# Patch embedding and first norms in a two-layer vision tower on one core: room for every input tile, norms by groups of tiles, and another place for a weight split

## Chip, cores and metric

One core of a Trainium2 chip runs the whole forward pass as one program. The metric is device time in microseconds (us). The engines are TensorE (PE; its weight loads are PEld), VectorE (DVE), ScalarE (ACT), GpSimd (POOL) and SyncE (SP), which only issues transfers. Each engine works through its own instructions in the order in which they are written; semaphores order the engines against each other.

## The reference, cut to what matters

```python
x5 = concatenate([x] + shifts(x), -1)          # 32 images of 96x96x3, five shifted copies
tokens = patchify(x5, 16)                       # 32*36 tokens of 3840 features
ln = (tokens - mean) * rsqrt(var + 1e-3) * gamma + beta
h = ln @ W + b                                  # 1152 tokens of 192
h = h + attention0(layernorm(h))                # 12 heads of 16
h = h + moe0(layernorm(h))                      # 16 experts, top 2, and 2 shared experts
h = h + attention1(layernorm(h))                # 12 heads of 64
h = h + moe1(layernorm(h))                      # 8 experts, top 2
```

## The kernel before

The 1152 tokens are held as 11 tiles (`NT`) of 108 tokens (three images). The five shifts are folded into the weights: `weff` (121 taps x 8 chunks x 193 columns) is summed by ACT (line 1110) and DVE (line 1425) from `w5`, whose four pieces of 0.9 MB SP loads first.

**Patch tiles.** Each tile of the input (`xcol`, 408 KB) is loaded by SP (`load_tile`, line 453) into one of two buffers in the tile `shared`; SP waits until PE has done the tile that held the buffer before. PE multiplies it with `weff` (line 673, 16 matrix instructions). Beside it ACT squares the tile (line 1122), DVE sums the squares (line 1444), and PE brings that sum over the partitions (line 676). ACT copies the result to `h` and the two moments to `tst` (lines 1115 and 1116). `alternating` writes the first three tiles out and runs the rest as a loop.

**Norms.** After the last tile PE makes the column sums of `weff` (line 680) and spreads the constant row (line 683). Then DVE, for all 11 tiles at once, turns moments into an inverse root (lines 1465 to 1470; ACT gives the first root, line 1128, and `inverse_root` refines it), scales `h` in two passes (lines 1473 and 1477), and runs the first layer norm: `bn_stats` (line 1490), `bn_aggr` (1493), a second inverse root, and `xn` (line 1498). PE transposes `xn` in `turn` (line 701), with four banks of PSUM; ACT evacuates to `xh` (line 1135) and DVE the remainder to `xl` (line 1503). Attention waits for all 11 tiles.

**POOL.** It fetches the weights of attention 0 when input tile 1 has landed (line 544), the router's weights, and the output weights `wo` and `bo` of attention 1; it splits the weights of attention 0 and of the routers in high and low halves (`split`, lines 556 to 560). When all patch tiles are done it splits the first shared expert's three pieces in the same way into `wah`, `wal`, which lie in `shared`, and then issues 11 transfers that zero the slots in DRAM (line 575).

**Attention 0** goes group by group (one group is one tile of tokens). PE's order for a group is: scores of the next group, queries and keys of the one after, a transpose of the row maxima (line 757), shifted scores, values, and the product with the probabilities. DVE takes the maxima straight from PSUM (line 1542); its order is context, maxima, splitting of the probabilities, of queries and keys, of values, then adding the context to `h` and its statistics (line 1518). ACT ends each group with the two exponentials (line 1166).

Of the kernel before, what the change touches and what calls it, by code (L numbers as in the profile page):

```python
# [133 lines left out]
def program(nc, const, xcol, w5, gamma5, beta5, tok_b, a0_w, a1_w, a1_wo, a1_bo, gate0, gate1,  # L134
# [7 lines left out]
    def sems(name, n):  # L142
# [33 lines left out]
    xc = shared[:TP, 0:2 * TAP_CHUNKS * G].rearrange("p (s c t) -> p s c t", s=2, c=TAP_CHUNKS)  # L176
    xsq = shared[:TP, 2 * TAP_CHUNKS * G:4 * TAP_CHUNKS * G].rearrange("p (s c t) -> p s c t", s=2, c=TAP_CHUNKS)
# [50 lines left out]
           for s in range(2)]  # L228
# [50 lines left out]
    wt_out = sb("wt_out", [G, 2, TB[1]])  # L279
    xn_rows = slots_dram[SLOTS0:SLOTS0 + ROWS, :]  # L280
# [12 lines left out]
    s_att_split, s_gate_split, s_shared_split, s_high = (sem("s_att_split"), sem("s_gate_split"),  # L293
                                                         sem("s_shared_split"), sem("s_high"))
    s_const_set, s_zfill, s_setup, s_weff = sem("s_const_set"), sem("s_zfill"), sem("s_setup"), sem("s_weff")
    s_const_ps, s_crow, s_crep = sem("s_const_ps"), sem("s_crow"), sem("s_crep")
    t_in, t_sq, t_red, t_mm, t_h = sems("t_in", 2), sems("t_sq", 2), sems("t_red", 2), sems("t_mm", 2), sems("t_h", 2)
# [22 lines left out]
    def alternating(eng, first, count, step):  # L320

        while first < 3:
            step(first, first % 2, first // 2)
            first, count = first + 1, count - 1
        if count // 2:
            with eng.Fori(0, count // 2) as i:
                for j in (first, first + 1):
                    step(2 * i + j, j % 2, i + j // 2)  # L330
        if count % 2:
            last = first + count - 1
            step(last, last % 2, last // 2)
# [95 lines left out]
    TURN = ((KD, KD), (128, HALF), (128, HALF), (128, HALF))  # L429

# [7 lines left out]
    with block:  # L438

        @block.sync  # L440
        def _(sp):
# [9 lines left out]
            def load_tile(t, s, k):  # L451
                sp.wait_ge(t_mm[s], k)
                sp.dma_start(xc[:, s, :, :], xcol[bass.ds(t, 1)].rearrange("a p c t -> (a p) c t")
                             ).then_inc(t_in[s], 16)
# [81 lines left out]
        def _(pool):  # L536
# [6 lines left out]
            pool.wait_ge(t_in[1], 16)  # L543
# [3 lines left out]
            pool.dma_start(wo[:, :, :], a1_wo).then_inc(s_wo, 16)  # L547
            pool.dma_start(bo[:, :], a1_bo).then_inc(s_wo, 16)
# [20 lines left out]
            for s in range(2):  # L569
                pool.wait_ge(t_mm[s], (NT + 1 - s) // 2)  # L570
            for p in range(PIECES):
                pool.wait_ge(s_shared_in[p], 32)
                split(wah[0][:, p, :], wal[0][:, p, :], wraw[:, p, :], s_shared_split)
            for lo in range(0, SLOTS, FILL_ROWS):
                pool.dma_start(slots_dram[lo:lo + FILL_ROWS, :].rearrange("(p r) n -> p (r n)", r=6), zero[:, :]
                               ).then_inc(s_zfill, 16)

# [75 lines left out]
        def _(pe):  # L653

            pe.wait_ge(s_beta, 16)
            n = 0
            for c in range(TAP_CHUNKS):
                if c % 2 == 0:
                    pe.wait_ge(s_w5[c // 2], 16)
                for g in range(5):  # L660
                    mm = nc.tensor.matmul(ps[:1, 5, 0:D], b5_sb[:, c, g:g + 1], w5_sb[:, c, g, :],
                                          start=n == 0, stop=n == 5 * TAP_CHUNKS - 1)
                    n += 1
            mm.then_inc(s_const_ps, 1)
            pe.wait_ge(s_const, 16)
            pe.wait_ge(s_weff, 1)


            def tile(t, s, k):
                pe.wait_ge(t_in[s], 16 * (k + 1))  # L670
                pe.wait_ge(t_h[s], k)
                for c in range(TAP_CHUNKS):
                    nc.tensor.matmul(ps[:G, s, 0:D + 1], xc[:, s, c, :], weff[:, c, :],  # L673
                                     start=c == 0, stop=c == TAP_CHUNKS - 1)
                pe.wait_ge(t_red[s], k + 1)
                nc.tensor.matmul(ps[:G, s, D + 1:D + 2], xss[:, s, :], cst[:TP, C_COUNT:C_COUNT + 1],
                                 start=True, stop=True).then_inc(t_mm[s], 1)
            alternating(pe, 0, NT, tile)
            for c in range(TAP_CHUNKS):
                nc.tensor.matmul(ps[:G, 4, 0:D], ones[:TP, :G], weff[:, c, 0:D],  # L680
                                 start=c == 0, stop=c == TAP_CHUNKS - 1)
            pe.wait_ge(s_crow, 1)
            nc.tensor.matmul(ps[:G, 6, 0:D], ones[:1, :G], crow[:, :], start=True, stop=True).then_inc(s_crep, 1)
            pe.wait_ge(t_h[0], (NT + 1) // 2)
            pe.wait_ge(t_h[1], NT // 2)
# [7 lines left out]
            def turn(i):  # L693

                for t in range(NT):
                    pe.wait_ge(n_xn, NT * i + t + 1)
                    if t >= 4:
                        pe.wait_ge(n_xt, NT * i + t - 3)
                    w, step = TURN[i]
                    for c in range(2):  # L700
                        mm = nc.tensor.transpose(ps[:w, t % 4, c * G:(c + 1) * G],  # L701
                                                 xn[:, t, c * step:c * step + w], ident[:G, :G])
                    mm.then_inc(n_tp, 1)
                pe.wait_ge(n_xt, NT * (i + 1))
# [391 lines left out]
            for l in range(2):  # L1096
                turn(2 * l)
                (attention0, attention1)[l]()
                turn(2 * l + 1)
                experts(l)  # L1100
# [3 lines left out]
        def _(act):  # L1104
# [8 lines left out]
            def take_tile(t, s, k):  # L1113
                act.wait_ge(t_mm[s], k + 1)
                nc.scalar.copy(h[:, bass.ds(t, 1), :].rearrange("p a n -> p (a n)"), ps[:G, s, 0:D])
                nc.scalar.copy(tst[:, bass.ds(t, 1), :].rearrange("p a n -> p (a n)"), ps[:G, s, D:D + 2]
                               ).then_inc(t_h[s], 1)

            def square(t, s, k):
                act.wait_ge(t_in[s], 16 * (k + 1))  # L1120
                act.wait_ge(t_red[s], k)
                nc.scalar.activation(xsq[:, s, :, :], xc[:, s, :, :], ACT.Square).then_inc(t_sq[s], 1)
                take_tile(t, s, k)
            alternating(act, 0, NT, square)

            def root(n):
                act.wait_ge(s_var, n)
                nc.scalar.activation(rstd[:, :], rinv[:, :], ACT.Sqrt).then_inc(s_root, 1)
            root(1)

            def evacuate_turned(i):
                for t in range(NT):
# [3 lines left out]
                                  ps[:w, t % 4, 0:2 * G].rearrange("p (c t) -> p c t", c=2), X_SCALE  # L1136
                                  ).then_inc(n_xh, 1)

# [6 lines left out]
            def attention0():  # L1145
# [32 lines left out]
                for g in range(-1, NT):  # L1178
# [216 lines left out]
            for l in range(2):  # L1395
                root(2 * l + 2)
                evacuate_turned(2 * l)
                (attention0, attention1)[l]()
                root(2 * l + 3)
# [5 lines left out]
        def _(dve):  # L1405
# [14 lines left out]
            for c in range(0, TAP_CHUNKS, 2):  # L1420
                dve.wait_ge(s_w5[c // 2], 16)
                dve.wait_ge(s_fold, c + 2)
                for g in range(1, 5):
# [4 lines left out]
                    link(op)  # L1428
# [12 lines left out]
            def tile(t, s, k):  # L1441
                dve.wait_ge(t_sq[s], k + 1)
                dve.wait_ge(t_mm[s], k)
                nc.vector.tensor_reduce(xss[:, s, :], xsq[:, s, :, :].rearrange("p c t -> p t c"), AX.X, ALU.add
# [602 lines left out]
```

## Time and profile before

| | |
|---|---|
| runs timed | 829.76, 832.74, 834.77 us; median 832.74 us |
| the profiled execution | 836.89 us, of which 835.1 us lie between its first and last instruction |
| PE, DVE, ACT, POOL busy | 677.1, 490.4, 331.6, 172.6 us |
| patch tiles on PE | from 33.7 to about 77.7 us |
| column sums, norms, transposes | to 110.4 us |
| attention 0 | from 110.4 to about 185 us |

Times in the trace count from the span's start. Engine shares are means over stages with quite different limits, so each stage is read by itself: which engine is busy in it, and what the others wait for.

### The profile page before, as it was taken

Reading aid. Unit: us, or ns where it says so; the run is one execution under the profiler, and the core shown is the slowest. Engines: PE = TensorE matmul, PEld = TensorE weight load, DVE = VectorE, ACT = ScalarE, POOL = GpSimd, SP = SyncE. Lnnn points to the kernel's source line nnn. Section 1 sums busy time; section 2 is a strip of 40 time slices with the busy share of each in tenths; the row PEclk is TensorE's granted clock in tenths of the full one; section 3 lists DMA queues with packets and bytes.
Section 4 is the critical chain, followed back from the end, with each engine's and each line's share of the span. In section 5 each row is a group of like instructions: output and inputs, shape, how many; then the busy total and the mean of one; then the engine's idle time right before and its main releaser. Section 6 shows DMA issues by size and latency. Waiting matters only on the chain. (4 is left out here: it accounts for less than half of the span.)

```text
span 835.1 us, 20335 instructions
## 1 busy us (share of the span) xinstructions
PE 677.1 (81%) x8001; PEld 569.9 (68%) x8001; DVE 490.4 (59%) x1070; ACT 331.6 (40%) x658; POOL 172.6 (21%) x172
## 2 busy tenths in 40 slices
PE   4687069995879889999999856899998633899992
PEld 1476059985556689999986645888887533577772
DVE  2444947886463455555533455877787555778760
ACT  1133045654212354454431113554444301777761
POOL 3342600000046000000007300000000004267754
PEclk9999569995689999999999995999999655999997
DMA  6636520003032467887852100000000104666623
GB/s 162 180 110 145 205 108 4 4 4 85 1 86 61 120 192 225 228 240 222 223 162 58 32 1 1 7 10 6 10 10 10 49 6 134 183 153 172 174 44 66
DMA packets 38366, 81.24 MB, mean 97 GB/s; under 512 B 7767, under 2 KB 19279, under 8 KB 38278
## 3 DMA queue, kind: packets, MB, share of 16 engines
q1 hardware_dynamic: 28902, 64.21, 28.0%
q0 software_dynamic: 9392, 16.02, 7.3%
q8 instruction: 52, 0.85, 0.4%
q14 instruction: 20, 0.16, 0.1%
HBM read 65.75 MB, written 15.32 MB: 97 GB/s over the span
## 5 line engine op out<-in xcount | busy, mean ns | idle before, releaser
L1483 DVE SCALAR_TENSOR_TENSOR shared<-wraw,shared 128x768 f16<-128x768 f32 x75 | 71.5, 955 | 12.7 <-ACT shared L1143 11.6
L1143 ACT ACTIVATE shared<-wraw 128x768 f16<-128x768 f32 x75 | 62.6, 837 | 17.4 <-DMA wraw<-e_wa 17.0
L1023 PE MATMUL ps<-wd,hb 128*96 128x192 f32 x384 | 66.2, 329 | 0.7 <-ACT ysb L1310 0.7
L1023 PEld LDWEIGHTS ps<-wd,hb 128*96 128x96 f32 x384 | 61.1, 163 | 3.4 <-issue 3.4
L593 POOL DMA_INDIRECT big<-slots,slot_i x22 | 21.8, 989 | 177.2 <-SPq L526 170.8
L584 POOL DMA_INDIRECT slots<-xn,slot_i x22 | 23.8, 1082 | 146.7 <-DVE slot_i L1762 140.3
L701 PE MATMUL ps<-cst,xn 108*128 108x108 f32 (+1 forms) x88 | 18.0, 389 | 44.2 <-DVE xn L1498 38.1
L607 POOL COPY tok_in<-tok_of 108x3 uint32<-108x3 uint32 (+1 forms) x9 | 5.7, 631 | 228.5 <-DVE tok_of L1803 228.5
L1275 ACT ACTIVATE silu<-ps 128x432 f32<-128x432 f32 (+1 forms) x36 | 17.9, 501 | 86.1 <-PE ps L408 81.6
L965 PE MATMUL ps<-wd,big 128*108 128x192 f32 x264 | 44.4, 328 | 8.5 <-DVE big L1835 8.5
L631 POOL DMA_INDIRECT slots<-work,tok_out x24 | 43.5, 1815 | 35.2 <-issue 22.4
L965 PEld LDWEIGHTS ps<-wd,big 128*108 128x108 f32 x264 | 42.5, 173 | 11.1 <-DVE big L1835 11.1
L701 PEld LDWEIGHTS ps<-cst,xn 108*128 108x128 f32 (+1 forms) x88 | 14.1, 208 | 47.9 <-issue 39.9
L1895 DVE SCALAR_TENSOR_TENSOR hb<-ps,silu 128x384 f32<-128x384 f32 x48 | 26.6, 554 | 33.0 <-ACT silu L1304 33.0
L397 PE MATMUL ps<-xgh,shared 128*128 128x192 f16 x192 | 41.2, 254 | 2.2 <-DVE shared L1483 2.2
L1835 DVE SCALAR_TENSOR_TENSOR big<-ps,silu 128x432 f32<-128x432 f32 (+1 forms) x36 | 19.6, 568 | 37.4 <-ACT silu L1275 36.6
L400 PE MATMUL ps<-xgh,shared 128*128 128x192 f16 x192 | 41.0, 253 | 0.0
L690 PE MATMUL ps<-big 128*108 128x192 f16 x432 | 40.2, 248 | 0.6 <-ACT work L1349 0.6
L673 PE MATMUL ps<-weff,shared 121*108 121x193 f32 x176 | 33.1, 342 | 8.9 <-DMA shared<-xcol 8.0
L690 PEld LDWEIGHTS ps<-big 128*108 128x108 f16 x432 | 35.8, 128 | 6.4 <-issue 5.6
L1304 ACT ACTIVATE silu<-ps 128x384 f32<-128x384 f32 x48 | 23.4, 488 | 40.4 <-PE ps L408 40.4
L673 PEld LDWEIGHTS ps<-weff,shared 121*108 121x108 f32 x176 | 29.4, 179 | 10.1 <-DMA shared<-xcol 5.7
(302 smaller groups left out, 2247.3 us busy)
## 6 DMA issues: line engine op xcount, KB each, us to landing
wraw<-e_wa SPq DMA_DIRECT2D x48, 288.0 KB, 3.3
wd<-e_wd SPq DMA_DIRECT2D x24, 576.0 KB, 5.7
wraw<-e_wa SPq DMA_DIRECT2D x48, 192.0 KB, 3.6
slots<-zero POOLq DMA_DIRECT2D x11, 576.0 KB, 8.3
wraw<-e_wa SPq DMA_DIRECT2D x48, 96.0 KB, 3.3
shared<-xcol SPq DMA_DIRECT2D x11, 408.4 KB
big<-w SPq DMA_DIRECT2D x4, 907.5 KB
xg<-slots SPq DMA_DIRECT2D x16, 144.0 KB, 5.0
```

Of the source, the lines that this page charges most:

```text
L397: nc.tensor.matmul(outs[0], left[a][:, 0, :], right[b][:, 0, :], start=start and n == 0, stop=False, skip_group_check=True)
L400: nc.tensor.matmul(outs[1], left[a][:, 1, :], right[b][:, 1, :], start=start and n == 0, stop=False, skip_group_check=True)
L584: nc.gpsimd.indirect_dma_start(out=slots_dram, out_offset=bass.IndirectOffsetOnAxis(ap=slot_i[:rows, k, t:t + 1], axis=0), in_=xn[:rows, t ...
L631: nc.gpsimd.indirect_dma_start(out=slots_dram, element_offset=(SLOTS0 + ROWS) * D, out_offset=bass.IndirectOffsetOnAxis(ap=tok_out[:, s, j ...
L673: nc.tensor.matmul(ps[:G, s, 0:D + 1], xc[:, s, c, :], weff[:, c, :], start=c == 0, stop=c == TAP_CHUNKS - 1)
L690: mm = nc.tensor.matmul(out, left[a], right[b], start=start and n == 0, stop=stop and n == 2)
L701: mm = nc.tensor.transpose(ps[:w, t % 4, c * G:(c + 1) * G], xn[:, t, c * step:c * step + w], ident[:G, :G])
L965: mm = nc.tensor.matmul(ps[:G, 6 + ny % 2, 0:D], hsh[:, q, j * G:(j + 1) * G], wd[:, 0, q, :], start=q == 0, stop=q == HC - 1)
L1023: mm = nc.tensor.matmul(ps[:BT[l], 7, j * D:(j + 1) * D], hb[:, s, o:o + BT[l]], wd[:, s, q, :], start=q == 0, stop=q == HC - 1)
L1143: nc.scalar.mul(wah[s][:, p, :], wraw[:, p, :], W_SCALE).then_inc(B[l]["wh"], 1)
L1483: nc.vector.scalar_tensor_tensor(out=wal[s][:, p, :], in0=wraw[:, p, :], scalar=W_SCALE, in1=wah[s][:, p, :], op0=ALU.mult, op1=ALU.subtra ...
L1895: nc.vector.scalar_tensor_tensor(out=hb[:, s, 2 * third * BLOCK[l]:2 * (third + 1) * BLOCK[l]], in0=ps[:, 2 * third + 1, 0:2 * BLOCK[l]], ...
```

## The change

Every input tile gets a place of its own: seven in `shared`, three in `work`, one in `hb`; the squares go to `wd`. SP issues a tile as soon as the fourth tile before it has landed, without waiting for PE. The loops are written out. The column sums and the constant row move before and just behind the first patch tile. The token norm and the first layer norm are done in three groups of 4, 4 and 3 tiles, placed between the sums of squares on DVE; the transposes of the first group stand behind tile 8 on PE, with two banks of PSUM (2 and 3) for this turn. POOL no longer splits the shared expert: ACT makes the high half (as in line 1143) and DVE the low half (as in line 1483) of one piece at the end of groups 2, 4 and 6 of attention 0. The loads of `wo` and `bo` move behind the zeroing transfers, and that of the shared expert's down weights waits for the last sum of squares.

```diff
-            alternating(sp, 0, NT, load_tile)
+            for t in range(NT):
+                if t >= 4:
+                    sp.wait_ge(*landed(t - 4))
+                sp.dma_start(xc(t), xcol[t]).then_inc(t_in[t % 4], 16)
             for p in range(PIECES):
                 load_piece(sp, p, (0, sh_wa), s_shared_in[p])
+            sp.wait_ge(t_red, NT)
             sp.dma_start(wd[:, 0, :, :]...)
...
@@ gpsimd
-            for p in range(PIECES):
-                pool.wait_ge(s_shared_in[p], 32)
-                split(wah[0][:, p, :], wal[0][:, p, :], wraw[:, p, :], s_shared_split)
...
@@ tensor
+            for t in range(NT):
+                tile(t)
+                if t == 0:
+                    pe.wait_ge(s_crow, 1)
+                    nc.tensor.matmul(ps[:G, 6, 0:D], ones[:1, :G], crow[:, :], ...).then_inc(s_crep, 1)
+                if t == 8:
+                    turn(0, GROUPS[0])
+            turn(0, GROUPS[1])
+            turn(0, GROUPS[2])
...
@@ scalar
+            square(0)
+            for t in range(NT):
+                if t < NT - 1:
+                    square(t + 1)
+                take_tile(t)
+                if t == 4:
+                    root(1, GROUPS[0])
+                if t == 6:
+                    root(2, GROUPS[0])
+                if t == 8:
+                    root(3, GROUPS[1])
+                    evacuate_turned(0, GROUPS[0])
+                if t == 9:
+                    root(4, GROUPS[1])
+            root(5, GROUPS[2])
+            evacuate_turned(0, GROUPS[1])
+            root(6, GROUPS[2])
+            evacuate_turned(0, GROUPS[2])
...
@@ vector
+            for t in range(3):
+                sum_squares(t)
+            dve.wait_ge(s_crep, 2)
+            nc.vector.tensor_copy(cs_sb[:, 0, :], ps[:G, 4, 0:D])
+            link(nc.vector.tensor_copy(cs_sb[:, 1, :], ps[:G, 6, 0:D]))
+            for t in range(3, 6):
+                sum_squares(t)
+            finish_tiles(GROUPS[0], 1)
+            for t in (6, 7):
+                sum_squares(t)
+            normalise(0, 2, GROUPS[0])
+            sum_squares(8)
+            finish_tiles(GROUPS[1], 3)
+            sum_squares(9)
+            split_turned(0, GROUPS[0])
+            sum_squares(10)
+            normalise(0, 4, GROUPS[1])
+            finish_tiles(GROUPS[2], 5)
+            split_turned(0, GROUPS[1])
+            normalise(0, 6, GROUPS[2])
+            split_turned(0, GROUPS[2])
...
@@ attention0, end of group g, scalar and vector
+                    if g in SPLIT_AT:
+                        p = SPLIT_AT.index(g)
+                        act.wait_ge(s_shared_in[p], 32)
+                        nc.scalar.mul(wah[0][:, p, :], wraw[:, p, :], W_SCALE).then_inc(s_shared_hi, 1)
+                    if g in SPLIT_AT:
+                        p = SPLIT_AT.index(g)
+                        dve.wait_ge(s_shared_hi, p + 1)
+                        nc.vector.scalar_tensor_tensor(out=wal[0][:, p, :], ...).then_inc(s_shared_split, 1)
```

`finish_tiles` holds lines 1465 to 1490 of before, `normalise` lines 1493 to 1498, `split_turned` line 1503, each for the tiles of one group; a sum of squares waits for the square and for PE's use of the sum two tiles earlier.

## Rows read from the trace of the kernel before

**Rows 1.** Busy time by stretch; stretch, length, engines' busy us (count), clock, DMA, GB/s.

```profile
33.50:77.90 44.40, 35.45 (x199) 32.52 (x199) 19.68 (x15) 12.75 (x30) 18.08 (x20) 0.96 0.56 147
77.90:110.40 32.50, 7.78 (x42) 6.07 (x42) 27.43 (x84) 5.91 (x16) 19.56 (x20) 0.61 0.60 222
110.40:185.00 74.60, 68.81 (x1830) 65.24 (x1830) 53.23 (x96) 41.59 (x83) 0.00 (x0) 0.91 0.01 4
```

**Rows 2.** Last patch tile in the timeline: start, length, engine, line, instruction, [idle before].

```profile
74.96 2.88 PE L673 MATMUL ps<-weff,shared 121*108 121x193 f32 x16 [1.04 <-DMA shared<-xcol]
75.89 1.72 DVE L1444 TENSOR_REDUCE xss<-shared 121x108 f32<-121x864 f32 x1 [2.38 <-ACT shared L1122]
...
77.67 0.34 PE L676 MATMUL ps<-cst,xss 121*108 121x1 f32 x2
...
77.89 2.85 PE L680 MATMUL ps<-weff,cst 121*108 121x192 f32 x16
...
78.55 1.28 ACT L1128 ACT_TABLE_LOAD   x1
```

**Rows 3.** Timeline of the norms, POOL's issuing and the first product of attention 0.

```profile
81.94 0.94 DVE L1465 TENSOR_SCALAR tst<-tst 108x22 f32<-108x22 f32 x1
...
87.63 6.19 DVE L1473 SCALAR_TENSOR_TENSOR h<-h,rstd,cs_sb 108x192 f32<-108x192 f32 x11
...
92.23 5.89 POOL L575 DMA_DIRECT2D slots<-zero  x11
93.85 3.71 DVE L1477 SCALAR_TENSOR_TENSOR h<-cs_sb,shift,h 108x192 f32<-108x192 f32 x11
97.60 2.96 DVE L1490 BATCH_NORM_STATS2 st<-h 108x6 f32<-108x192 f32 x11
...
101.46 0.17 DVE L1495 TENSOR_SCALAR var<-mv 108x11 f32<-108x11 f32 x1
...
103.05 1.25 DVE L1498 TENSOR_SCALAR xn<-h,mv,rstd 108x192 f32<-108x192 f32 x4
...
110.40 0.27 PE L690 MATMUL ps<-xh,at_hi 128*128 128x108 f16 x1 [0.85 <-DVE xl L1503]
```

**Rows 4.** Timeline, first patch tiles: landings, POOL's load and split, clock.

```profile
31.25 0.92 ACT L1122 ACTIVATE shared<-shared 121x864 f32<-121x864 f32 x1 [1.09 <-DMA shared<-xcol]
...
33.59 0.76 POOL L544 DMA_DIRECT2D work<-a_w  x1 [25.47 <-DMA shared<-xcol]
...
42.73 4.41 PE L673 MATMUL ps<-weff,shared 121*108 121x193 f32 x16 [2.69 <-DMA shared<-xcol]
...
46.77 3.83 POOL L560 TENSOR_TENSOR at_lo<-work,at_hi 128x1920 f16<-128x1920 f32 x1
...
47.19 2.90 PE L673 MATMUL ps<-weff,shared 121*108 121x193 f32 x16
```

**Rows 5.** Timeline, one group of attention 0 in its middle.

```profile
170.93 1.51 DVE L1542 TENSOR_REDUCE cst<-ps 108x12 f32<-108x1296 f32 x1
...
172.54 0.27 PE L757 MATMUL ps<-cst 108*128 108x108 f32 x1
...
174.91 1.30 ACT L1166 ACTIVATE big<-ps 108x648 f32<-108x648 f32 x2
...
175.71 0.36 DVE L1518 BATCH_NORM_STATS2 st<-h 108x6 f32<-108x192 f32 x1
...
176.45 0.23 DVE L1555 RECIPROCAL rs<-ps 108x12 f32<-108x12 f32 x1 [0.38 <-PE ps L690]
...
177.20 1.51 DVE L1542 TENSOR_REDUCE cst<-ps 108x12 f32<-108x1296 f32 x1
```

**Rows 6.** The page's costliest groups: the two splits of one weight piece.

```profile
L1483 DVE SCALAR_TENSOR_TENSOR shared<-wraw,shared 128x768 f16<-128x768 f32 x75 | 71.5, 955 | 12.7 <-ACT shared L1143 11.6
L1143 ACT ACTIVATE shared<-wraw 128x768 f16<-128x768 f32 x75 | 62.6, 837 | 17.4 <-DMA wraw<-e_wa 17.0
```

**Rows 7.** Busy time by stretch at the start of attention 0.

```profile
118.80:125.80 7.00, 3.86 (x129) 3.43 (x128) 1.54 (x4) 4.79 (x8) 0.00 (x0) 0.99 0.01 2
125.80:132.00 6.20, 6.20 (x127) 5.91 (x125) 3.74 (x6) 2.44 (x6) 0.00 (x0) 0.72 0.01 3
```

More of the change, by code:

```diff
@@ L318, in program, with landed @@
     GROUPS = [range(0, 4), range(4, 8), range(8, NT)]
[L320 to L333, printed above, removed]
+    def landed(t):
+        return t_in[t % 4], 16 * (t // 4 + 1)
     def over_blocks(pairs, step):
@@ L429, in program @@
     TURN = ((KD, KD), (128, HALF), (128, HALF), (128, HALF))
+    TURN_BANKS = ((2, 3), range(4), range(4), range(4))
     def in_group(i, x):
@@ L542, in _ @@
                 pool.wait_ge(s_const_set, n + 1)
-            pool.wait_ge(t_in[1], 16)
+            pool.wait_ge(*landed(1))
             pool.dma_start(araw[0], a0_w).then_inc(s_attw[0], 16)
@@ L1111, in _, with take_tile, square, root @@
                                      ).then_inc(s_fold, 1)
[L1113 to L1126, printed above, removed]
+            def take_tile(t):
+                act.wait_ge(t_mm, t + 1)
+                nc.scalar.copy(h[:, t, :], ps[:G, t % 2, 0:D])
+                nc.scalar.copy(tst[:, t, :], ps[:G, t % 2, D:D + 2]).then_inc(t_h, 1)
+            def square(t):
+                act.wait_ge(*landed(t))
+                if t >= 2:
+                    act.wait_ge(t_red, t - 1)
+                nc.scalar.activation(xsq[:, t % 2, :, :], xc(t), ACT.Square).then_inc(t_sq, 1)
+            def root(n, tiles=range(NT)):
+                part = slice(tiles[0], tiles[-1] + 1)
                 act.wait_ge(s_var, n)
[L1128 to L1132, printed above, removed]
+                nc.scalar.activation(rstd[:, part], rinv[:, part], ACT.Sqrt).then_inc(s_root, 1)
+            def evacuate_turned(i, tiles=range(NT)):
+                banks = len(TURN_BANKS[i])
+                for t in tiles:
                     act.wait_ge(n_tp, NT * i + t + 1)
@@ new lines, in normalise @@
+            def normalise(i, n, tiles=range(NT)):
+                part = slice(tiles[0], tiles[-1] + 1)
+                dve.wait_ge(n_stat, NT * i + tiles[-1] + 1)
+                for t in tiles:
+                    op = nc.vector.bn_aggr(mv[:, t, :], st6[:, t, :])
+                link(op)
+                link(nc.vector.tensor_scalar(var[:, part], mv[:, part, 1], LN_EPS, None, ALU.add))
+                inverse_root(n, part)
+                for t in tiles:
+                    nc.vector.tensor_scalar(xn[:, t, :], h[:, t, :], mv[:, t, 0:1], rstd[:, t:t + 1],
+                                            ALU.subtract, ALU.mult).then_inc(n_xn, 1)
@@ new lines, in split_turned @@
+            def split_turned(i, tiles=range(NT)):
+                banks = len(TURN_BANKS[i])
+                for t in tiles:
+                    dve.wait_ge(n_xh, NT * i + t + 1)
+                    w = TURN[i][0]
+                    nc.vector.scalar_tensor_tensor(
+                        out=xl[:w, :, t * G:(t + 1) * G],
+                        in0=ps[:w, TURN_BANKS[i][t % banks], 0:2 * G].rearrange("p (c t) -> p c t", c=2), scalar=X_SCALE,
+                        in1=xh[:w, :, t * G:(t + 1) * G], op0=ALU.mult, op1=ALU.subtract).then_inc(n_xt, 1)
@@ L1467, in _ @@
-            link(nc.vector.tensor_tensor(var[:, :], tst[:, :, 1], var[:, :], ALU.subtract))
-            link(nc.vector.tensor_scalar(var[:, :], var[:, :], TOK_EPS, None, ALU.add))
-            inverse_root(1)
-            link(nc.vector.scalar_tensor_tensor(out=shift[:, :], in0=tst[:, :, 0], scalar=-1.0, in1=rstd[:, :],
-                                                op0=ALU.mult, op1=ALU.mult))
-            for t in range(NT):
-                op = nc.vector.scalar_tensor_tensor(out=h[:, t, :], in0=h[:, t, :], scalar=rstd[:, t:t + 1],
-                                                    in1=cs_sb[:, 1, :], op0=ALU.mult, op1=ALU.add)
@@ L1475, in _ @@
-            link(op)
-            for t in range(NT):
-                op = nc.vector.scalar_tensor_tensor(out=h[:, t, :], in0=cs_sb[:, 0, :], scalar=shift[:, t:t + 1],
-                                                    in1=h[:, t, :], op0=ALU.mult, op1=ALU.add)
-            link(op)
+            for t in range(3, 6):
[5 more added lines that the diff above has]
+            sum_squares(8)
```

189 lines of the change are left out of this document (104 added, 85 removed).

## The prediction

> **What bounds the kernel now.** I read the busy time by stretch first. From 33.5 to 77.9 PE is busy 35.45 of 44.4 us, DVE 19.68. From there to 110.4 PE is busy 7.78 of 32.5 us and DVE 27.43; in attention 0 PE has 68.81 of 74.6 [rows 1]. So the first stretch is PE with gaps, the second is DVE alone, the third is PE. Then I read each in the timeline. In the patch stretch the last tile shows the gap: its product waited 1.04 us for the transfer, because the buffer was asked for only when PE had left it; from product to the next thing on PE are 77.89 - 74.96 = 2.93 us, which is PE's own pace, while 44 us for 11 tiles are 4.0 each [rows 2]. In the norm stretch one chain on DVE runs from 81.94 to the `xn` writes at 103.05, and PE's first product of attention stands at 110.40 [rows 3]. Two prices there look swollen: the first scaling pass costs 6.19/11 = 0.563 us a tile, the second, with the same shape, 3.71/11 = 0.337. Up to 92.23 POOL was splitting weights, beside the first pass; from then on it issued transfers for 5.89 us, beside the second [rows 3]. I take 0.337 as the free price.
>
> **The change part by part.** After the change DVE, not PE, sets the patch and norm time. PE needs 11 x 2.93 = 32.2 us from about 34 on; DVE needs 11 sums at 1.72 + 0.02 = 19.1 us and in addition three groups of norms, and it does them in one written order.
>
> *Start.* Column sums move to PE before the first tile: 2.85/8 = 0.36 us a chunk, the last pair behind the fold, so tile 0 starts at 33.8 to 34.1 instead of 33.7; cover is PE's wait for the weights, without it 2.85 us. Tile 0 landed at about 31.2 and tile 1 at 33.5 (ACT and POOL are released by them), so 2.3 us a tile when transfers queue back to back [rows 4]. Tile 5, which the sixth sum needs, then lands at 33.5 + 4 x 2.3 = 42.7 if nothing shares, and 5.4 us later, 48.1, if all of POOL's 960 KB (2.35 tiles) goes first. DVE can end the sixth sum at 47.6 at the earliest, by PE's pace (it needs the product of tile 3, 34 + 4 x 2.93 = 45.7), and at 51.0 by the late landing (square 0.92, sum 1.74, hand-overs). I take 49.5.
>
> *DVE's chain from there.* Finishing four tiles: four small operations at 0.2, then 1.4 for the inverse root (101.46 to 103.05 is 1.59, less one operation [rows 3]), 0.2 for the shift, eight passes at 0.337 = 2.7, four `bn_stats` at 2.96/11 = 1.1: 6.2 us; three tiles 5.3. Normalising four: 0.35 for `bn_aggr` (100.56 to 101.46 for eleven), 1.6, four `xn` writes at 1.25/4 = 1.25: 3.2; three tiles to their first `xn` 1.9. Turning a group: eleven tiles took 110.40 - 103.05 = 7.35 us from the first `xn`, 0.67 each; with two banks two tiles go in one round of PE, ACT and DVE. I take 2.1 for four whose first two are on PE already, and 3.2 from the first `xn` of the last three to attention. The sum: 49.5; finish 0 55.7; sums 6 and 7 59.2; normalise 0 62.4; sum 8 64.1; finish 1 70.3; sum 9 72.0; turn 0 and a wait for square 10 of 0.6, 74.7; sum 10 76.4; normalise 1 79.6; finish 2 84.9; turn 1 87.0; first `xn` 88.9; attention at **92.1**.
>
> *Added waits.* Behind tile 8 PE waits in the first group's transposes: two fit the banks, the third needs DVE's split, which stands behind finish 1 and sum 9. Queued behind that wait are tiles 9 and 10, and finish 2 waits for tile 10. By the chain PE is released at about 73.5; two tiles at 2.93 and the copies end near 80, just when normalise 1 ends. So there is no slack, and PE will have been idle for 7 us. The tile behind an idle time of 2.69 us ran 4.41 us, and the next one 2.90 again [rows 4]: 1.5 for one tile at the low clock, 3.0 for both; I take 2.2. ACT stands in `root` until DVE asks; the squares behind it are not due until the next sum.
>
> *POOL.* Its three splits leave the norm stretch. That is the gain of the 0.337. The split of attention's weights stays, and ended at 46.77 + 3.83 = 50.6 [rows 4]. If its load shares with the tiles and comes 2 to 4 us later, it lies over finish 0. There the first small operation cost 0.94 instead of 0.17, a pass 0.563 [rows 3]: between 0 and 3.5 us, I take 1.0. The moved transfers cost nothing: zeroing is issued 10 us earlier, beside norms that load nothing, and `wo` and `bo` are read in attention 1. The down weights wait for the last sum, over 100 us before their use.
>
> Attention thus begins at 92.1 + 2.2 + 1.0 = 95.3, **15.1 us earlier**; ends 91 and 100.
>
> *Attention.* PE is the bound there, and one engine stands close to it: maxima that begin at 170.93 end at 172.44, PE's transpose of them begins at 172.54. A group later they begin at 177.20, so a group is 6.27 us, and DVE has between 176.07 and 176.45 only 0.38 us free [rows 5]. A piece goes in just there: ACT's half (0.837) begins when the exponentials end, 174.91 + 1.30 = 176.21, DVE's half (0.955 [rows 6]) waits for it: 177.05 to 178.05. Reciprocal and context follow, for which 176.45 to 177.20 was room enough, 0.75, and the maxima begin at 178.8 instead of 177.20, 1.6 later. Hidden is the 0.1 of slack: 1.5 us a piece, **4.5 us** for three; ends 0 (the two halves run while PE has other work) and 6.
>
> The sum: -15.1 + 4.5 = **-10.6 us**. The profiled execution, 836.9 us, would become 826.3; it stood 4.2 above the median of the runs, so from 832.7 I forecast **822.1 us**. Behind attention 0 everything is tied by semaphores and moves along.
>
> **The rivals.**
>
> *The pieces hide in attention* (0 to 1 us). For: ACT and DVE are busy 41.59 and 53.23 of 74.6 us. Against: the row of 0.1 us slack. Then -15.1 + 0.5: 818.
>
> *The function table is changed between squares and roots.* One load of 1.28 us stood before the first root [rows 2], and it doesn't show whether a square runs from the roots' table. If it doesn't, squares and roots alternate: seven loads for one. Those before a root lie in ACT's wait for DVE, mostly; those before squares 6 and 8 fall in waiting time; late come square 10 (1.28), root 3 (1.0) and root 4 (0.7): 3 us, 825. Copies ran behind every table in this trace without a load, so I give it little. The Trainium skill says in "ScalarE: Activation LUTs", Table sets: the hidden batching unit, that calls should be batched by table set; its section What ACT_TABLE_LOAD costs adds a drain of 1.38 us, and with that an estimate of the delay would be about 6 us, 828. The row agrees with its 1283 ns; no run here shows the drain, nor square and root alternating.
>
> *The clock falls behind each piece.* After a stretch in the first groups in which PE was idle 3.14 of 7.00 us, 6.20 us ran at a clock share of 0.72 [rows 7], 1.7 us lost. A gap of 1.04 us in each patch tile left the stretch at 0.96 [rows 1, 2]. A gap of 1.5 lies between. With all three: 5 us more, 827.
>
> *Slower: DVE stays swollen.* All finishing and normalising run at the price that stood beside POOL's splits, because what swelled them was not POOL's arithmetic but being packed between other engines' SBUF traffic, now the tiles, squares and zeroing. Small operations up to the shift then cost 87.63 - 81.94 = 5.7 us instead of 2.4, a pass 0.563 instead of 0.337 [rows 3]: 5.1 us more for each finish of four tiles, 4.7 for that of three, and some 5 for the three normalisings, 20 in all, 19 of them not yet counted. Attention would begin at 114 and the time would be 832.7 + 3.9 + 4.5 = 841. The point from which it decides is 10.6 us of swelling. Against: the second pass at 0.337 ran while POOL issued transfers and DMA moved 222 GB/s in that stretch [rows 1, 3].
>
> **How the numbers follow.** Forecast 0.62 (817.5 to 826.5); pieces hidden 0.15 (814 to 818); table 0.08; clock 0.10; slower 0.05. The range that leaves 2 in 10 out is 814.5 to 828. What a measurement of this kernel can tell from no change is about 0.5%, 4.2 us. Faster by more than that (below 828.6) is the forecast, hidden pieces, and most of table and clock: 0.87; within it 0.09; slower 0.04.
>
> **What would show each step.** Attention's first product at 95 (91 to 100); DVE busy without breaks from about 48 to 87, its passes at 0.337; an idle time of PE of about 7 us behind tile 8, and tile 9 at about 4.4 us; no table load between squares; three gaps of 1.5 us on PE in attention, in groups 2, 4 and 6, and the stretch from its first product to its last longer by 4.5. It is wrong if sums of squares wait for transfers after tile 6, if a pass costs 0.56, or if attention shows no such gap.

## The result, and the profile after

The changed kernel took 829.65 us (median of 20 runs) beside 835.36 us for the kernel before: a ratio of 0.9941, 95% interval 0.9922 to 0.996, some 5 us or 0.6% faster. The forecast was 10.6 us, so the sign was right and the size twice too large. The forecast time, 822.1 us, also started from the median of three runs of the kernel before, 832.74; twenty have 835.36, and 2.6 of the 7.5 us between 822.1 and 829.65 come from that. The profiled execution took 832.0 us, with a span of 830.1 against 835.1.

The page of the changed kernel: its span and the engines' busy time.

```profile
span 830.1 us, 20265 instructions
...
PE 677.0 (82%) x8001; PEld 570.3 (69%) x8001; DVE 497.5 (60%) x1105; ACT 332.4 (40%) x665; POOL 158.4 (19%) x163
```

DVE is busy 7.1 us longer than before, and its three halves of weight pieces, 0.96 us each, are only 2.9 of that. The stations of the two profiles, in us from the span's start:

| | before | forecast | after |
|---|---|---|---|
| DVE begins to finish the first group ("finish 0") | – | 49.5 | 49.79 |
| ... and ends it | – | 56.7 with POOL's 1.0 | 62.0 |
| first product of attention 0 [rows 3] | 110.40 | 95.3 | 101.09 |
| `bn_aggr` behind attention 0 | 198.99 | 188.4 | 192.06 |
| `bn_aggr` behind attention 1 | 655.99 | 645.4 | 648.94 |
| end of the span | 835.1 | 824.5 | 830.1 |

Attention begins 9.3 us earlier, not 15.1, and its stretch is 2.4 us longer, not 4.5. From `bn_aggr` behind attention 1 to the end the two profiles differ by 2.1 us, in a stage that no edit touches; in the profiles of all the kernels below that stage took between 179.0 and 182.2 us, so I count it to no edit.

**Where the chain fell behind.** The timeline of the changed kernel where DVE finishes the first group (start, length, engine, line, instruction, idle time before).

```profile
46.28 5.07 POOL L559 TENSOR_SCALAR work<-work 128x1920 f32<-128x1920 f32 x1 [6.89 <-DMA work<-a_w]
...
49.44 1.28 ACT L1148 ACT_TABLE_LOAD   x1
...
49.79 1.59 DVE L1508 TENSOR_SCALAR tst<-tst 108x8 f32<-108x8 f32 x1
...
51.41 0.16 DVE L1509 TENSOR_TENSOR var<-tst 108x4 f32<-108x4 f32 x1
51.42 1.81 POOL L561 CAST at_hi<-work 128x1920 f16<-128x1920 f32 x1
...
51.61 1.63 DVE L1510 TENSOR_TENSOR var<-tst,var 108x4 f32<-108x4 f32 x1
...
53.31 3.82 POOL L563 TENSOR_TENSOR at_lo<-work,at_hi 128x1920 f16<-128x1920 f32 x1
53.48 0.18 DVE L1496 RECIPROCAL rinv<-var 108x4 f32<-108x4 f32 x1
...
53.87 0.91 ACT L1143 ACTIVATE wd<-shared 121x864 f32<-121x864 f32 x1
53.99 3.17 DVE L1499 TENSOR_TENSOR rinv<-rstd 108x4 f32<-108x4 f32 x1 [0.33 <-ACT rstd L1148]
```

POOL's split of attention 0's weights lies exactly here: its load was issued beside the tiles and had landed at 46.28, where the split begins; in the kernel before the split began at 39.72 and ended at 50.6 [rows 4], here it ends at 57.13. Read the ends, not the lengths: DVE's first operation ends at 51.38, POOL's first instruction at 51.35; DVE's third at 53.24, POOL's second at 53.23; DVE's 3.17 us one at 57.16, POOL's third at 57.13. The operation of 0.16 at 51.41 began between two of POOL's and was not held. Three operations that cost 0.17 each in a free stretch took 6.39. The reciprocal (0.18, at 53.48) ran beside POOL undisturbed, as the sums of squares do. The Trainium skill's "GPSIMD Engine Reference", section Specifications, says that POOL's SBUF interfaces are shared with VectorE, with contention for instructions in a two-port mode or with two SBUF inputs; the trace agrees for the held operations with two inputs and for the reciprocal and the sums, which have one and are not held. Whether the held TENSOR_SCALAR (one input) runs in a two-port mode the trace does not show. It does show for how long these three were held: to the end of POOL's instruction. The run in six parts, below, shows that not every hold lasts that long.

**What that set off on PE.** The same timeline further on, PE's waits and the low clock.

```profile
62.00 3.28 DVE L1491 TENSOR_REDUCE xss<-wd 121x108 f32<-121x864 f32 x2
...
63.72 0.52 PE L692 MATMUL ps<-cst,xss 121*108 121x1 f32 x2 [9.19 <-DVE xss L1491]
...
64.10 4.57 PE L689 MATMUL ps<-weff,work 121*108 121x193 f32 x16
...
71.89 0.22 ACT L1148 ACTIVATE rstd<-rinv 108x4 f32<-108x4 f32 x1
...
79.17 0.93 PE L710 MATMUL ps<-cst,xn 108*96 108x108 f32 x4 [7.18 <-DVE xl L1543]
...
79.89 5.14 PE L689 MATMUL ps<-weff,work 121*108 121x193 f32 x16
...
84.99 2.85 PE L689 MATMUL ps<-weff,hb 121*108 121x193 f32 x16
```

The stretches of the slow tiles, 7 and 9 (stretch, length, engines' busy us and count, clock, DMA, GB/s):

```profile
64.10:68.60 4.50, 4.50 (x19) 4.30 (x19) 3.97 (x16) 1.40 (x4) 0.00 (x0) 0.61 0.00 0
79.90:84.90 5.00, 5.00 (x20) 4.73 (x18) 3.08 (x9) 1.38 (x3) 0.00 (x0) 0.52 0.15 30
```

PE stood 9.19 us for the sum of squares of tile 6, which waited behind finish 0, and the next tile ran 4.57 us at a granted clock of 0.61. Behind tile 8 it stood 7.18 us in the first group's transposes, tile 9 took 5.14 us at a clock of 0.52, and tile 10 again 2.85. ACT's root of the second group (71.89) stood behind the copies of tile 8, which had been late for the same reason.

**In attention.** ACT's rows, DVE's rows and PE's row of group 2 of the changed kernel, each from that engine's timeline.

```profile
133.12 1.30 ACT L1205 ACTIVATE big<-ps 108x648 f32<-108x648 f32 x2
134.30 0.85 ACT L1234 ACTIVATE shared<-wraw 128x768 f16<-128x768 f32 x1
...
133.92 0.36 DVE L1581 BATCH_NORM_STATS2 st<-h 108x6 f32<-108x192 f32 x1
135.19 0.96 DVE L1648 SCALAR_TENSOR_TENSOR shared<-wraw,shared 128x768 f16<-128x768 f32 x1 [0.91 <-ACT shared L1234]
...
136.60 1.50 DVE L1605 TENSOR_REDUCE cst<-ps 108x12 f32<-108x1296 f32 x1
...
138.15 0.31 PE L775 MATMUL ps<-cst 108*128 108x108 f32 x1 [0.97 <-DVE cst L1605]
```

The exponentials end at 134.42, ACT's half follows, and DVE, done with its statistics at 134.28, stands 0.91 us for it. The maxima begin at 136.60, 7.46 us behind those of the group before (129.14), against 6.27 without a piece [rows 5]: 1.19 us. PE's waits for the maxima from 120 to 176 us (us in total, times, longest):

```profile
PE ps L775 <- DVE cst L1605: 2.9, 3, 1.0
```

### The profile page after: what moved, and what is told of

Same layout as the page of the kernel before. It is cut to its first block and busy times, and to the rows that moved or that the text cites. A ratio compares the mean times of both kernels' runs of the same rounds, so it can differ in the third digit from the quotient of the medians.

```text
span 830.1 us, 20265 instructions
## 1 busy us (share of the span) xinstructions
PE 677.0 (82%) x8001; PEld 570.3 (69%) x8001; DVE 497.5 (60%) x1105; ACT 332.4 (40%) x665; POOL 158.4 (19%) x163
## 5 line engine op out<-in xcount | busy, mean ns | idle before, releaser
L612 POOL DMA_INDIRECT work<-slots,tok_in x27 | 32.2, 1193 | 13.7 <-POOLq L610 8.2
L401 PE MATMUL ps<-xh,shared 128*128 128x432 f16 (+1 forms) x72 | 24.8, 349 | 9.5 <-DVE big L1904 8.7
```

The lines of the kernel that those rows point to most:

```text
L401: nc.tensor.matmul(outs[0], left[a][:, 0, :], right[b][:, 0, :], start=start and n == 0, stop=False, skip_group_check=True)
L612: nc.gpsimd.indirect_dma_start(out=xg1[:, s, j, :], out_offset=None, in_=slots_dram, element_offset=SLOTS0 * D, in_offset=bass.IndirectOff ...
```

## The experiments

Each is an edit of the changed kernel and computes the same result. Times are medians of 6 runs (20 for the changed kernel); ratios are to the kernel before, run on the same chip in the same session. The changed kernel went beside a median of 835.36 for the kernel before, the first four runs of the table below it beside 834.5, the last four, on another chip, beside 836.7, so across these sessions the ratios compare better than the times. The last three columns are from one profile of each kernel, in us. The first product of a tile comes at 32.3 to 34.3, differently in each profile and ahead of anything that these edits touch; so the place of attention is best counted from there.

| run | us | ratio, 95% interval | first product | attention 0 begins | its stretch to `bn_aggr` |
|---|---|---|---|---|---|
| before | 835.36, 834.5, 836.7 | 1 | 33.70 | 110.40 | 88.59 |
| changed | 829.65 | 0.9941, 0.9922 to 0.996 | 34.27 | 101.09 | 90.97 |
| early load | 824.9 | 0.9873, 0.9831 to 0.9914 | 33.42 | 94.30 | 91.56 |
| no groups | 817.28 | 0.979, 0.9755 to 0.9825 | 32.30 | 87.23 | 90.05 |
| piece before values | 825.11 | 0.9875, 0.9825 to 0.9924 | 33.32 | 100.20 | 85.66 |
| all three | 817.81 | 0.9799, 0.9763 to 0.9836 | 32.34 | 87.26 | 83.83 |
| early load, no groups | 818.33 | 0.9809, 0.9763 to 0.9855 | 33.91 | 88.85 | 89.94 |
| no groups, piece before values | 814.96 | 0.9769, 0.9727 to 0.9812 | 33.30 | 88.23 | 86.03 |
| no groups, split back on POOL | 821.19 | 0.9837, 0.9793 to 0.988 | 33.88 | 96.01 | 84.78 |
| POOL's split in six | 823.44 | 0.987, 0.9826 to 0.9914 | 32.51 | 95.24 | 87.62 |

### Early load: is it POOL that holds DVE?

```diff
                 sp.dma_start(xc(t), xcol[t]).then_inc(t_in[t % 4], 16)
+                if t == 1:
+                    sp.dma_start(araw[0], a0_w).then_inc(s_attw[0], 16)
...
-            pool.dma_start(araw[0], a0_w).then_inc(s_attw[0], 16)
```

> The changed kernel, with one difference: the weights of attention 0 are loaded by SP between input tiles 1 and 2, not by POOL beside the tiles, so that POOL's split of them is over before DVE finishes the first group of tiles. Theory (POOL's arithmetic holds DVE up): in the changed kernel the small operations of finish 0 took 1.59, 1.63 and 3.17 us, ending with POOL's instructions; here they take 0.17 each, finish 0 about 6.3 us instead of 12.2, attention 0 begins at 95 to 96 instead of 101.1, and the time falls by 5 to 6 us. Rival (the groups lose the time anyway, by PE's waits behind tile 8 and its low clock): finish 0 gets shorter, but attention begins at 99 or later, 0 to 2 us gained.

The timeline of this run at finish 0:

```profile
44.20 3.85 POOL L564 TENSOR_TENSOR at_lo<-work,at_hi 128x1920 f16<-128x1920 f32 x1
...
48.25 0.18 DVE L1509 TENSOR_SCALAR tst<-tst 108x8 f32<-108x8 f32 x1
...
50.12 0.16 DVE L1500 TENSOR_TENSOR rinv<-rstd 108x4 f32<-108x4 f32 x1 [0.89 <-ACT rstd L1149]
...
51.12 1.41 DVE L1517 SCALAR_TENSOR_TENSOR h<-h,rstd,cs_sb 108x192 f32<-108x192 f32 x4
...
52.56 1.41 DVE L1521 SCALAR_TENSOR_TENSOR h<-cs_sb,shift,h 108x192 f32<-108x192 f32 x4
```

POOL's last long instruction ends at 48.05, finish 0 begins at 48.25. Its small operations take 0.16 to 0.18, its two passes 1.41 for four tiles, and finish 0 as a whole 6.8 us (48.25 to 55.05) instead of 12.2: 5.4 less. Attention begins at 94.30, 6.8 us earlier than in the changed kernel; 0.9 of that is a first product that came earlier in this profile, and 5.9 are left. The time falls by 0.7 points of the ratio, some 5.7 us, and the two intervals do not overlap. The theory holds, and the rival (attention at 99 or later) falls. What remains is a chain close to the forecast one (95.3).

### No groups: what do the groups bring?

```diff
-                if t == 8:
-                    turn(0, GROUPS[0])
-            turn(0, GROUPS[1])
-            turn(0, GROUPS[2])
+            turn(0)
...
-            finish_tiles(GROUPS[0], 1)
-            for t in (6, 7):
-                sum_squares(t)
-            normalise(0, 2, GROUPS[0])
...
+            for t in range(3, NT):
+                sum_squares(t)
+            finish_tiles(range(NT), 1)
+            normalise(0, 2)
+            split_turned(0)
```

ACT's roots and copies follow the same order. PE turns all eleven tiles behind the last product, with four banks.

> The changed kernel with the norms of the first stage in one group of eleven behind the last tile, as before the change, and with four banks for that turn; room for all tiles, the moved column sums and the weight pieces in attention stay. Theory (the groups cost more than they bring, because each block of norms on DVE stops PE's tiles): tiles end at 66 (34 + 11 x 2.9), the norms need 2.4 + 11 x 0.94 + 2.4 + 7.35 = 22.5 us, attention begins at 89 instead of 101.1, 12 us gained. Rival (the groups hide norms behind the tiles): attention begins later than 101, since 23 us of norms then lie bare.

The timeline of this run from the last tile to attention:

```profile
63.67 0.26 PE L692 MATMUL ps<-cst,xss 121*108 121x1 f32 x2
...
64.38 0.18 DVE L1495 TENSOR_SCALAR tst<-tst 108x22 f32<-108x22 f32 x1 [3.10 <-ACT tst L1134]
...
66.94 3.71 DVE L1503 SCALAR_TENSOR_TENSOR h<-h,rstd,cs_sb 108x192 f32<-108x192 f32 x11
...
70.68 3.71 DVE L1507 SCALAR_TENSOR_TENSOR h<-cs_sb,shift,h 108x192 f32<-108x192 f32 x11
...
87.23 0.27 PE L698 MATMUL ps<-xh,at_hi 128*128 128x108 f16 x1 [0.85 <-DVE xl L1530]
```

The last tile is done at 63.9, against 87.9 in the changed kernel. The norms then lie bare and take 23.3 us, with passes at 3.71 for eleven tiles (0.337 each, the free price of [rows 3]), and attention begins at 87.23. Against the changed kernel that is 13.9 us earlier, 11.9 counted from the first product, and 1.5 points of the ratio. The rival falls: the groups did not hide the norms, they stopped the tiles. PE's tiles and DVE's sums need 31.6 us together in this run (32.30 to 63.93). In the changed kernel 22.5 us of norms stood between the sums (finish 0 12.2, normalise 0 3.1, finish 1 7.2) and made DVE the bound; finish 0 and finish 1 left PE idle for 9.19 and 7.18 us, and the next tile ran at the low clock. Of the 11.9 us one half is POOL's: between the two runs with the early load, which differ in the groups alone, attention begins 60.88 and 54.94 us behind the first product, so the groups by themselves cost 5.9 us there. The edit takes away three things at once: the order on DVE, the place of the first transposes ahead of tile 9, and the two banks. Which of them costs most was not tried.

### Piece before values: what does a weight piece cost?

```diff
                     if g < NT - 2:
                         take_qk(g + 2, 1)
+                    if g in SPLIT_AT:
+                        p = SPLIT_AT.index(g)
+                        act.wait_ge(s_shared_in[p], 32)
+                        nc.scalar.mul(wah[0][:, p, :], wraw[:, p, :], W_SCALE).then_inc(s_shared_hi, 1)
                     if g < NT - 1:
                         take_v(g + 1)
                         for i in range(ng):
                             exponentials(g + 1, i)
-                    if g in SPLIT_AT:
...
```

> The changed kernel, with ACT's half of a weight piece moved in front of the values and the exponentials of its group, where ACT sat idle for 1.24 us; DVE's half stays at the end of the group. Theory (the price of a piece is mostly DVE's wait of 0.91 us for ACT's half): DVE's half begins right behind the statistics, PE's transpose of the maxima is late by 0.2 us instead of 1.19 in groups 2, 4 and 6, 3 us gained in all. Rival (the price is DVE's own 0.96 us, in a group in which it had 0.4 to 0.8 us free): late by 0.6 or more, under 1.8 us gained.

The timeline of this run, group 2:

```profile
129.65 0.85 ACT L1230 ACTIVATE shared<-wraw 128x768 f16<-128x768 f32 x1
...
132.03 0.36 DVE L1581 BATCH_NORM_STATS2 st<-h 108x6 f32<-108x192 f32 x1
...
132.30 0.94 DVE L1648 SCALAR_TENSOR_TENSOR shared<-wraw,shared 128x768 f16<-128x768 f32 x1
...
133.70 1.50 DVE L1605 TENSOR_REDUCE cst<-ps 108x12 f32<-108x1296 f32 x1
```

DVE's half now follows its statistics without a wait, and the maxima begin at 133.70, 6.45 us behind those of the group before (127.25): 0.19 us a piece instead of 1.19, in all three groups. So the price was the hand-over from ACT, not DVE's own 0.96. The stretch became 5.3 us shorter, not 3: the pieces are 3.0 of it, 1.3 lie behind the last maxima, where the clock stayed high longer (below), and 1.0 at the start, before any piece. The ratio fell by 0.66 points, some 5.5 us, with intervals that just touch; the 3 us of the pieces are shown by the rows, not by the time.

### All three together, and in pairs

> The changed kernel with all three differences together: early load of attention 0's weights, no groups, ACT's half ahead of the values. If the three mechanisms are separate: attention begins at 89, the pieces cost 0.6 us in all, 15 us less than the changed kernel; the early load adds nothing here, since no norm lies beside POOL's split any more. If the gains overlap: 12 us or less.

> The changed kernel without groups and with the early load of attention 0's weights by SP; the weight pieces of attention stay as in the changed kernel. With the run without groups and the run with all three it tells whether the early load does anything when no norm lies beside POOL's split. Theory (it frees only norms that POOL's split stood beside, and there are none here): the same as without groups, 817 within 2 us, attention at 87.2. Rival (the 960 KB in SP's queue hold tiles 2 to 10 back): tiles end later than 64.2 and the time is 2 to 5 us longer.

> The changed kernel without groups and with ACT's half of a piece ahead of the values; the load of attention 0's weights stays with POOL. Theory: attention begins at 87.2, a piece costs 0.2 us instead of 1.19, so 3 us less than without groups alone: 814. Rival (the clock level at the end of attention gives and takes as much as the pieces, so their 3 us do not show in the median): 817, with attention's last groups at the low clock for longer in the profile.

Early load with no groups has a ratio of 0.9809 beside 0.979 without it, a difference within the intervals: no gain, as expected. Attention begins at 88.85 beside 87.23, but the first product came later by the same 1.6 us: from it to the last product of a tile both need 31.5 us, to attention 54.94 and 54.93. So the tiles were not held back, and the rival falls.

No groups and the piece ahead of the values gave 0.9769, 0.2 points or some 2 us below no groups alone, where 3 were expected. These intervals overlap too, so the times don't show the gain; in the profile a piece costs 0.18 us, and the end of attention is not longer but shorter than in the run without groups (14.0 us from the last maxima to `bn_aggr` beside 15.5), which is not what the rival said.

All three gave 0.9799, 1.4 points or some 12 us below the changed kernel where 15 were expected; its profile has every step in place (attention at 87.26, 54.92 behind the first product, pieces at 0.18, a span of 810.9), but its runs go from 812.73 to 819.85, and its interval covers both rivals. The kernel without groups and with the piece ahead of the values has the lowest median of all, 814.96, below both kernels of this study.

### Split back on POOL: what was the move worth?

The kernel without groups, with the shared expert's split on POOL behind the last tile, as in the kernel before, and no pieces in attention. This is the kernel before with room for all tiles, the earlier column sums and the moved transfers alone.

```diff
             pool.wait_ge(t_mm, NT)
+            for p in range(PIECES):
+                pool.wait_ge(s_shared_in[p], 32)
+                split(wah[0][:, p, :], wal[0][:, p, :], wraw[:, p, :], s_shared_split)
...
-                    if g in SPLIT_AT:
-                        p = SPLIT_AT.index(g)
-                        act.wait_ge(s_shared_in[p], 32)
-                        nc.scalar.mul(wah[0][:, p, :], wraw[:, p, :], W_SCALE).then_inc(s_shared_hi, 1)
...
```

> The changed kernel without groups, and with the shared expert's split back on POOL, behind the last tile, as before the change; attention 0 then has no weight pieces. What the move of the split is worth, alone. Theory: the small operations and the first pass of the norms stand beside POOL's split again (5.7 + 6.2 us instead of 2.4 + 3.7), attention begins at 93 instead of 87.2, the pieces' 3 x 1.19 = 3.6 us fall away, 2 us slower than without groups alone: 819. Rival (the move only paid with attention time what it took from the norms): equal or faster, 815 or less.

The timeline of this run:

```profile
68.73 1.64 POOL L563 TENSOR_TENSOR shared<-wraw,shared 128x768 f16<-128x768 f32 x1
68.91 1.48 DVE L1488 TENSOR_TENSOR rstd<-rstd,rinv 108x11 f32<-108x11 f32 x1
...
71.22 6.23 DVE L1502 SCALAR_TENSOR_TENSOR h<-h,rstd,cs_sb 108x192 f32<-108x192 f32 x11
...
77.48 5.67 DVE L1506 SCALAR_TENSOR_TENSOR h<-cs_sb,shift,h 108x192 f32<-108x192 f32 x11
```

Both passes, not only the first, take longer than the free 3.71 (6.23 and 5.67 for eleven tiles), and a small operation at 68.91 ends with POOL's instruction, at 70.39 and 70.37. Attention begins at 96.01, 8.8 us later than without that split, 7.2 counted from the first product. In ratios: room for the tiles, the earlier column sums and the moved transfers alone give 0.9837, 1.6% or 13.6 us; the move of the split brings 0.979, 0.5% or some 4 us more, where 2 were expected. The intervals of the two (0.9793 to 0.988, 0.9755 to 0.9825) overlap, so the second step is the likelier reading, not shown by the times alone. The stretch of attention doesn't compare: its end ran at the higher of the two clocks described at the end of this document.

### POOL's split in six: how long is DVE held?

```diff
-                split(ah, al, araw[l], s_att_split)
+                w = W_COLS // 6
+                for k in range(6):
+                    split(*(x[:, :, k * w:(k + 1) * w] for x in (ah, al, araw[l])), s_att_split)
...
-                pe.wait_ge(s_att_split, 1)
+                pe.wait_ge(s_att_split, 6)
```

> The changed kernel, with POOL's split of attention 0's weights cut into six parts of 160 columns by two, so that each of its instructions is a sixth as long; the load, the groups and all else stay. Theory (certain DVE operations do not start, or do not end, until POOL's current instruction has ended): no small operation in finish 0 takes longer than the longest of POOL's parts, about 0.9 us, instead of up to 3.17, and finish 0 gets 2 to 4 us shorter, if POOL's split still lies beside it. Rival (DVE is slowed in proportion to POOL's work): the sum of the held operations stays at about 6 us.

The timeline of this run at finish 0:

```profile
47.64 1.01 POOL L559 TENSOR_SCALAR work<-work 128x320 f32<-128x320 f32 x1
47.73 0.37 DVE L1511 TENSOR_TENSOR var<-tst 108x4 f32<-108x4 f32 x1
48.13 0.16 DVE L1512 TENSOR_TENSOR var<-tst,var 108x4 f32<-108x4 f32 x1
...
49.25 0.80 POOL L563 TENSOR_TENSOR at_lo<-work,at_hi 128x320 f16<-128x320 f32 x1
49.42 0.64 DVE L1502 TENSOR_TENSOR rinv<-rinv,var 108x4 f32<-108x4 f32 x1
...
50.91 2.34 DVE L1518 SCALAR_TENSOR_TENSOR h<-h,rstd,cs_sb 108x192 f32<-108x192 f32 x4
...
53.28 2.14 DVE L1522 SCALAR_TENSOR_TENSOR h<-cs_sb,shift,h 108x192 f32<-108x192 f32 x4
```

No small operation took more than 0.64 us, and that one ends at 50.06 with POOL's at 50.05. Finish 0 goes from 47.35 to 56.52, 9.2 us beside 12.2 in the changed kernel and 6.8 with the early load. The held operations take 2.1 us together, not 6, so the rival falls for them. The passes look slowed throughout, 0.585 and 0.535 us a tile instead of 0.353, but these are means over four tiles. One tile's pass at a time they are held like the small operations. Two passes of the first scaling in the kernel before, the first beside a TENSOR_SCALAR of POOL (87.53 to 89.66), the second beside a TENSOR_TENSOR:

```profile
88.82 0.41 DVE L1473 SCALAR_TENSOR_TENSOR h<-h,rstd,cs_sb 108x192 f32<-108x192 f32 x1
...
90.65 1.64 POOL L560 TENSOR_TENSOR shared<-wraw,shared 128x768 f16<-128x768 f32 x1
90.70 1.80 DVE L1473 SCALAR_TENSOR_TENSOR h<-h,rstd,cs_sb 108x192 f32<-108x192 f32 x1
```

The second ends at 92.50, 0.21 us behind POOL's instruction; the last pass of this run, 0.95 us long, ends at 55.42, again 0.21 behind POOL's (55.21). So the 0.563 a tile of [rows 3] was a mean of free and held passes. How long a hold lasts depends on POOL's instruction. Beside a running CAST or TENSOR_TENSOR of POOL every held operation of these traces ended with it, a pass about 0.2 us later. Beside POOL's TENSOR_SCALAR a hold can end earlier: here the operation at 47.73 ended at 48.10, POOL's at 48.65, and the next, at 48.13, was free. Why is open.

Attention begins 5.9 us earlier than in the changed kernel, 4.1 counted from the first product; finish 0 is 3.0 us of that.

## Why the prediction was wrong in size

- **The bound** was named rightly: with room for all tiles DVE's chain, not PE, sets the time to attention. From 49.8 to 70.9 DVE's longest gap is 0.33 us.
- **Start of the chain**: 49.5 forecast, 49.79 measured. Tile 5 had landed at 47.2, between the 42.7 and 48.1 of the forecast, and PE's pace held.
- **POOL, the step that failed**: I priced the split of attention's weights beside finish 0 at 1.0 us, between 0 and 3.5. The overlap was foreseen, its size was not. First, the split ended 6.5 us later than before (57.13, not 50.6), where I had assumed 2 to 4. Second, the price came from [rows 3], 0.94 for a small operation and 0.563 for a pass, beside POOL's instructions of 768 columns; but what DVE paid in finish 0 is the rest of each POOL instruction that it met, and these, of 1920 columns, are 1.8 to 5.1 us long. Finish 0 took 12.2 us instead of 6.2, so the term was 6.0. The early load run takes POOL away and has 6.8: 5.4 us are POOL's, and 0.6 is ACT's root behind its table load (DVE waits 0.89 us for it there, 0.33 here, where the table load lies beside the held operations). The run in six parts, with shorter POOL instructions, has 9.2. So the cause is shown.
- **Other steps of the chain**: sums 6 and 7 3.2 (3.5), normalise 0 3.1 (3.2), finish 1 7.2 (6.2; DVE stood 1.25 for ACT's root, which I had called free). Finish 0's 5.0 above its term, 1.0 of that root, 0.3 of the start and -0.5 of the rest make the 5.8 us by which attention came late.
- **PE's stops**: I named one, behind tile 8; the one of 9.19 us for the sum of tile 6 was not foreseen, and it is what made tile 8 and with it ACT's root late. The low clock behind tile 8 cost 2.3 us (tile 9 took 5.14 instead of 2.88; 2.2 forecast). The cause was as named, the size partly luck: 2.2 was the middle between one tile at 4.4 us and two, and it was one tile at 5.14.
- **Weight pieces**: 1.19 us each (1.5), at the place and by the hand-over named. The rival that hides them falls; so does the one of the clock, which is 1.00 from 128 to 140 and from 140 to 176, with the three gaps in it. The stretch grew by 2.4 us and not by three times 1.19, because the fourth maxima came 28.05 us behind attention's first product instead of 28.99, and a later group took 0.2 less: neither was forecast.
- **Function tables**: one load at 49.44, and the square at 53.87 ran behind the root's table without another. That rival falls. The drain of 1.38 us that the Trainium skill's "ScalarE: Activation LUTs", What ACT_TABLE_LOAD costs, adds to each change of set doesn't show either: at the start of attention an ACTIVATE ends at 110.50, the load runs from 110.52 to 111.80, and the next ACTIVATE begins at 111.81.
- **Slower by swollen DVE work**: 5.4 of its 20 us came, in finish 0 alone, about half of the 10.6 from which it would have decided. The mechanism I gave for it (other engines' SBUF traffic) is not what the runs show: in the early load run the passes ran at 0.353 beside tiles and squares; it is POOL's arithmetic.
- **What was not asked**: I compared the groups with the kernel before, never with the same kernel without them. The prediction's own numbers had it: tiles done at 66, then 2.4 + 11 x 0.94 + 2.4 + 7.35 = 22.5 us, attention at 89, earlier than the 95.3 of my chain. The run without groups shows 87.23, 11.9 us less than the changed kernel counted from the first product.

## What to carry to other kernels

Before you interleave a chain with another engine's loop, sum the interleaving engine's whole work against the loop's length. Here it was 19 us of sums and some 26 of norms by the forecast's own prices, against 32 of tiles; blocks of norms then stopped the tiles, and doing the two one after the other was quicker. Look at what ends together: an operation that takes many times its free duration and ends within 0.05 us of another engine's instruction is likely held by it, and then its price follows what is left of that instruction. Ask for single instructions: a merged row gives a mean in which free and held ones look alike. Where one engine hands a half result to another in a tight loop, place the first half in an earlier gap of its engine; here that took a price from 1.19 to 0.19 us.

## What the runs showed of the hardware that I had not expected

Small operations and scaling passes of DVE on SBUF were held while a POOL instruction ran, mostly to its end (3.17 us for one of 0.16), while a reciprocal and a sum over one input were not.

The clock level at the end of attention is not the same in each profile. Two stretches of 2 us just behind the last maxima, in the changed kernel (first fence; its first row is the stretch from 140 to 176) and in the run with all three edits; columns are stretch, length, busy us, clock, DMA, GB/s.

```profile
140.00:176.00 36.00, 34.06 (x951) 32.28 (x953) 30.00 (x57) 22.52 (x46) 0.00 (x0) 1.00 0.01 3
...
178.50:180.50 2.00, 2.00 (x61) 1.98 (x60) 1.04 (x2) 0.25 (x1) 0.00 (x0) 0.50 0.00 0
```

```profile
160.70:162.70 2.00, 2.00 (x76) 1.90 (x68) 1.01 (x2) 0.42 (x3) 0.00 (x0) 1.00 0.00 0
```

PE runs the same instructions in both, behind the same idle time of 1.61 us, in which it waits for the last maxima; but in the one it runs at 1.2 and in the other at 2.4 GHz. From the last maxima to `bn_aggr` the profiles have 15.5 us (before, changed, early load, no groups), 14.8 (early load and no groups), 14.7 (split in six), 14.2 (piece before values), 14.0 (no groups and piece before values) and 12.4 (all three, split back on POOL). The range is nearly as much as the three pieces cost, and it goes with no edit that I can name. Each kernel has one profile, so whether the same kernel shows both levels, and whether that is why all three together show less in the median than in their profile, is open.
